# Normalising on VectorE instead of ScalarE beside two GpSimd scatters, and a third buffer on the way to the edges

**Trace summary.** One profiled execution on the slowest core, in us unless ns is written; L12 is line 12 of the kernel. 1 busy time (PEld: TensorE's weight loads), 2 busy tenths in 40 slices (PEclk: granted clock), 3 DMA queues, 4 the chain that ended last, 5 costly groups with the idle time before them and its releaser, 6 DMA issues. The chain is left out here.

```text
span 6290.9 us, 55441 instructions
## 1 busy us (share of the span) xinstructions
PE 2374.9 (38%) x13505; PEld 2061.1 (33%) x13505; DVE 3741.5 (59%) x11627; ACT 2563.0 (41%) x6011; POOL 4184.9 (67%) x3941
## 2 busy tenths in 40 slices
PE   2555555236625544223333331445100034444541
PEld 1444444224414443223333331444100023344441
DVE  4555555656646677637777775677565534545552
ACT  1344443137733333236556663455332235561110
POOL 5777777577567553177777762777377766664776
PEclk9677777667756666566666665777555556665555
DMA  3333333223344444323333333455222224435330
GB/s 85 103 104 112 108 112 105 81 77 107 101 110 118 118 122 120 94 60 121 114 105 104 115 119 97 103 131 122 92 94 90 78 92 131 133 126 125 87 75 22
DMA packets 579482, 646.80 MB, mean 103 GB/s; under 512 B 425815, under 2 KB 445915, under 8 KB 579154
## 3 DMA queue, kind: packets, MB, share of 16 engines
q1 hardware_dynamic: 453266, 523.72, 26.6%
q0 software_dynamic: 125888, 119.48, 9.3%
HBM read 314.94 MB, written 338.42 MB: 104 GB/s over the span
## 5 line engine op out<-in xcount | busy, mean ns | idle before, releaser
L1494 POOL DMA_INDIRECT second_rows<-h1n,gnn_a_src x392 | 415.5, 1060 | 255.5 <-PEq L1571 122.2
L2326 POOL DMA_INDIRECT x3t<-third_rows_x3f,gnn_b_first_to x392 | 436.1, 1112 | 214.7 <-issue 123.2
L1505 POOL DMA_INDIRECT out<-last_out,gnn_a_to x392 | 417.4, 1065 | 196.5 <-issue 123.3
L1330 POOL DMA_INDIRECT h1n<-spread_rows,gnn_a_to x392 | 402.5, 1027 | 208.2 <-issue 120.2
L1914 POOL DMA_INDIRECT cosine_rows<-x1t,gnn_b_from x392 | 421.3, 1075 | 147.7 <-issue 119.2
L1918 POOL DMA_INDIRECT cosine_rows<-x1a,gnn_b_dst x392 | 437.6, 1116 | 119.5 <-issue 119.5
L2336 POOL DMA_INDIRECT xsrc<-third_rows_x3e,gnn_b_pos x392 | 391.4, 998 | 187.3 <-issue 123.8
L1499 POOL DMA_INDIRECT first_rows<-in_x,by_dst_a_dst x392 | 426.3, 1088 | 119.5 <-issue 119.5
L2156 POOL DMA_INDIRECT heads_rows<-x2t,gnn_b_next x392 | 410.3, 1047 | 137.9 <-issue 129.1
L1494 POOL DMA_INDIRECT first_rows<-in_x,gnn_a_src x392 | 410.3, 1047 | 119.3 <-issue 119.3
L834 PE MATMUL cosine_tl_ps_o<-gnn_wy,cosine_tl_tcp 128*125 128x128 f32 (+1 forms) x968 | 190.7, 376 | 612.6 <-DVE cosine_tl_y L906 607.5
(11 more groups left out here) (554 smaller groups left out, 9955.6 us busy)
## 6 DMA issues: line engine op xcount, KB each, us to landing
first_nf_xt<-in_x SPq DMA_DIRECT2D x50, 500.0 KB
h1n<-first_nf_h1t SPq DMA_DIRECT2D x50, 500.0 KB
third_rows_no_xt<-x3t SPq DMA_DIRECT2D x50, 500.0 KB
out<-third_rows_no_outt SPq DMA_DIRECT2D x50, 500.0 KB
cosine_tl_xt<-x1t SPq DMA_DIRECT2D x36, 500.0 KB
x3t<-cosine_tl_x3t SPq DMA_DIRECT2D x36, 500.0 KB
spread_ns_xt<-in_x SPq DMA_DIRECT2D x31, 500.0 KB
x1t<-spread_ns_x1t SPq DMA_DIRECT2D x31, 500.0 KB
```

The source lines that it names most:

```text
L1330: pool.indirect_dma_start(out=m.h1n, out_offset=at(m.a_to[:, k:k + 1]), in_=rows[:, c % 3, j, :], in_offset=None, bounds_check=N - 1, oob_ ...
L1494: pool.indirect_dma_start(out=rows[:, h, j, 0:D], out_offset=None, in_=source_tables[0], in_offset=at(m.a_src[:, c * G + j:c * G + j + 1]) ...
L1505: pool.indirect_dma_start(out=source_tables[0], out_offset=at(m.a_to[:, c * G + j:c * G + j + 1]), in_=out[:, c % 2, j, :], in_offset=None ...
L2326: pool.indirect_dma_start(out=m.x3t, out_offset=at(m.b_first_to[:, k:k + 1]), in_=x3f[:, c % 2, j, :], in_offset=None, bounds_check=S + m. ...
```

**Timings so far.**

| what | value |
|---|---|
| median of 3 runs | 6282.08 us |
| the profiled execution, its time | 6292.83 us |
| the profiled execution, its span | 6290.9 us |
| busy share of the span: GpSimd, VectorE, ScalarE, TensorE | 67%, 59%, 41%, 38% |
| scatter of the spread phase, L1330, x392 | 402.5 us busy, mean 1027 ns |
| scatter of x3, L2326, x392 | 436.1 us busy, mean 1112 ns |
| scatter to the edges, L2336, x392 | 391.4 us busy, mean 998 ns |

**Reference program.**

```python
x = _layernorm(x + _L0_gnn_ref(x, ...))   # two mean aggregations with matmuls, rows scaled to length 1
x = _layernorm(x + _L1_gnn_ref(x, ...))   # cosine weights per edge
x = _layernorm(x + _L2_gnn_ref(x, ...))   # four-head attention over edges
x = _layernorm(x + _L3_gnn_ref(x, ...))   # [x, mean of neighbours] @ W + b
# _layernorm: (x - mean) / sqrt(var + 1e-5) over the 64 features
```

**Modification.** In the spread phase the first 8 of the 16 rows of a dense tile are still normalised by ScalarE, one instruction each; the last 8 are done by VectorE in two instructions over 125 x 512 elements (times scale, plus shift). The same class in the second phase is left as it was. In the third rows phase all 28 columns of a chunk are normalised by VectorE in two instructions over 128 x 1792 elements, and ScalarE keeps only the square root. The tile `x3e`, through which x3 goes to the edges, has three buffers for two; its loads are issued three chunks ahead, where it was two.

```diff
 class NodeSecond:
-    def __init__(self, nc, m, ctx, x, x1, tiles):
+    def __init__(self, nc, m, ctx, x, x1, tiles, wide=0):
...
     def keep(self, sp, k):
         sp.wait_ge(self.x1_ready, k + 1)
+        if self.wide:
+            sp.wait_ge(self.halved, k + 1)
...
     def scalar(self, act, e):
         if self.has(e - 3):
             act.wait_ge(self.var_ready, e - 2)
+            if self.wide:
+                need(act, self.halved, e - 4)
...
     def normalise(self, act, k):
-        for j in range(K):
+        for j in range(K - self.wide):
...
     def vector(self, vec, e):
         if self.has(e - 2):
             need(vec, self.x1_ready, e - 4)
+            if self.wide:
+                need(vec, self.halved, e - 4)
...
+            if self.wide:
+                part = slice(K - self.wide, K)
+                to = self.x1t[:, k % 2, part, :]
+                vec.wait_ge(self.scale_ready, k + 1)
+                need(vec, self.kept[k % 2], DMA * (k // 2))
+                done.did(vec.tensor_tensor(to, xs[:, part, :], over_cols(self.rstd[:, k % 2, part], LANES, self.wide), ALU.mult))
+                vec.tensor_tensor(to, to, over_cols(self.shift[:, k % 2, part], LANES, self.wide), ALU.add).then_inc(self.halved, 1)
...
 def spread_phase
-        head = NodeSecond(nc, m, ctx, x, m.x1t[m.slots:, :], node_tiles)
+        head = NodeSecond(nc, m, ctx, x, m.x1t[m.slots:, :], node_tiles, wide=K // 2)
...
 def third_rows_phase
-        x3e, tmp, ... = sb("x3e", [P, 2, G, D]), ...
+        x3e, tmp, ... = sb("x3e", [P, 3, G, D]), ...
...
             def load_edges_of(c):
-                need(sp, spread[c % 2], DMA * G * (c // 2))
-                sp.dma_start(x3e[:, c % 2, :, :], ...).then_inc(x3_in[c % 2], DMA)
+                need(sp, spread[c % 3], DMA * G * (c // 3))
+                sp.dma_start(x3e[:, c % 3, :, :], ...).then_inc(x3_in[c % 3], DMA)
...
-            load_edges_of(0)
-            load_edges_of(1)
+            for c in range(3):
+                load_edges_of(c)
             sp.wait_ge(x3_sent, 1)
             for c in range(NCH):
                 for e in share(outs.events, c, NCH):
                     outs.sync(sp, e)
-                if c + 2 < NCH:
-                    load_edges_of(c + 2)
+                if c + 3 < NCH:
+                    load_edges_of(c + 3)
...
         def _(act):
                 act.wait_ge(var_ready, c + 1)
+                need(act, x3_ready, c)
                 act.activation(scale[:, :], var[:, :], ACT.Sqrt, ...).then_inc(rooted, 1)
-                act.wait_ge(scale_ready, c + 1)
-                for j in range(G):
-                    ins = act.activation(x3m[:, j, :], y[:, j, :], ACT.Identity, bias=shift[:, j:j + 1], scale=scale[:, j:j + 1])
-                ins.then_inc(x3_ready, 1)
...
         def _(vec):
+                vec.wait_ge(scale_ready, c + 1)
+                need(vec, along, G * c + 1 if c else 0)
+                done.did(vec.tensor_tensor(x3m[:, :, :], y[:, :, :], over_cols(scale[:, :], P, G), ALU.mult))
+                vec.tensor_tensor(x3m[:, :, :], x3m[:, :, :], over_cols(shift[:, :], P, G), ALU.add).then_inc(x3_ready, 1)
                 vec.wait_ge(x3_ready, c + 1)
```

More of the change, by code:

```diff
@@ L591 @@
 class NodeSecond:
-    def __init__(self, nc, m, ctx, x, x1, tiles):
-        self.m, self.tiles = m, list(tiles)
+    def __init__(self, nc, m, ctx, x, x1, tiles, wide=0):
+        self.m, self.tiles, self.wide = m, list(tiles), wide
         self.count = len(self.tiles)
@@ L608, in __init__ @@
             sem("ns_var_ready"), sem("ns_rooted"), sem("ns_scale_ready"), sem("ns_x1_ready"), sem("ns_step"))
+        self.halved = sem("ns_halved")
         self.xt = sb("ns_xt", [LANES, 5, K, D])
@@ L708, in vector @@
         k = e - 3
-        done = Steps(vec, self.step, 7 * k)
+        did = 8 if self.wide else 7
+        done = Steps(vec, self.step, did * k)
         if self.has(k):
@@ L738, in vector @@
                                      op0=ALU.mult, op1=ALU.mult).then_inc(self.scale_ready, 1)
-            assert done.count == 7 * (k + 1), done.count
+            if self.wide:
[5 more added lines that the diff above has]
+                vec.tensor_tensor(to, to, over_cols(self.shift[:, k % 2, part], LANES, self.wide), ALU.add).then_inc(self.halved, 1)
+            assert done.count == did * (k + 1), done.count
 class RowsThird:
@@ L2272, in third_rows_phase @@
         pair = lambda x: [sem(x + "0"), sem(x + "1")]
-        sums_in, x2_in, kept, sent, x3_in, spread = (pair("sums_in"), pair("x2_in"), pair("kept"), pair("sent"), pair("x3_in"),
-                                                    pair("spread"))
+        sums_in, x2_in, kept, sent, x3_in, spread = (pair("sums_in"), pair("x2_in"), pair("kept"), pair("sent"),
+                                                    pair("x3_in") + [sem("x3_in2")], pair("spread") + [sem("spread2")])
         begun, step, sums_used, x2_used, var_ready, rooted, scale_ready, x3_ready, along, carried, carry_ready, edge_ready = (
@@ L2280, in third_rows_phase @@
         full, y, x3m, x3f = sb("full", [P, G, ROW2]), sb("y", [P, G, D]), sb("x3m", [P, G, D]), sb("x3f", [P, 2, G, D])
-        x3e, tmp, rden, carry_x3 = sb("x3e", [P, 2, G, D]), sb("tmp", [P, G, D]), sb("rden", [P, G, HEADS]), sb("carry_x3", [P, D])
+        x3e, tmp, rden, carry_x3 = sb("x3e", [P, 3, G, D]), sb("tmp", [P, G, D]), sb("rden", [P, G, HEADS]), sb("carry_x3", [P, D])
         st = sb("st", [P, G, nc.vector.BN_STATS_DIM])
@@ L2296, in load_edges_of @@
             def load_edges_of(c):
-                need(sp, spread[c % 2], DMA * G * (c // 2))
-                sp.dma_start(x3e[:, c % 2, :, :], slots(m.x3d)[:, chunk(c), :]).then_inc(x3_in[c % 2], DMA)
+                need(sp, spread[c % 3], DMA * G * (c // 3))
+                sp.dma_start(x3e[:, c % 3, :, :], slots(m.x3d)[:, chunk(c), :]).then_inc(x3_in[c % 3], DMA)
             load(0)
@@ L2335, in _ @@
                     k = c * G + j
[L2336 to L2339, removed]
+                    pool.indirect_dma_start(out=m.xsrc, out_offset=at(m.b_pos[:, k:k + 1]), in_=x3e[:, c % 3, j, :],
+                                            in_offset=None, bounds_check=S - 1, oob_is_err=False).then_inc(spread[c % 3], DMA)
+            for h in range(3):
+                pool.wait_ge(spread[h], DMA * G * len(range(h, NCH, 3)))
         @block.tensor
@@ L2403, in _ @@
             for c in range(NCH):
-                h = c % 2
+                h = c % 3
                 done.did(vec.tensor_tensor(tmp[:, :, :], over_cols(m.b_head[:, chunk(c)], P, G), over_rows(carry_x3[:, :], P, G), ALU.mult))
-                vec.wait_ge(x3_in[h], DMA * (c // 2 + 1))
+                vec.wait_ge(x3_in[h], DMA * (c // 3 + 1))
                 vec.tensor_tensor(x3e[:, h, :, :], x3e[:, h, :, :], tmp[:, :, :], ALU.add).then_inc(edge_ready, 1)
```

**Estimate beforehand.** Dense tiles were taken to bound the first scatter, GpSimd's scatters x3's rows, and VectorE's addition the way to the edges. Terms -32, +22 and -8 us sum to -18, 6264 us, taken as 6260, range 6230 to 6288.

**After the run.** New time over old: 0.9943, so faster.

The kernel takes 6248.07 us (median of 4 runs, 6240.81 to 6253.12), the kernel before 6286.85 us beside it (median of 4, 6267.62 to 6291.75). The ratio is 0.9943, 95% interval 0.9919 to 0.9968: 0.57% faster, some 36 us. The profiled execution has a span of 6243.9 us for 6290.9.

The account below looks back on a forecast made before the run.

Parts of the forecast that it names:

- within 0.5%: Whole kernel: time within 0.5% of the kernel before, chance 0.57; faster by over 0.5% had 0.34, slower 0.09.
- The dense tiles, of whose 16 rows VectorE takes 8: Beside the first scatter: ScalarE saves 2.7 us, VectorE delays 1.4 us; about 1.25 us a tile over 26 tiles, -32 us.
- x3's rows, normalised by VectorE in two wide steps a chunk beside a scatter: Third rows phase: two more wide steps in 13 chunks cost 27 us, the first chunk gains 5 us; +22 us.
- the first chunk: Start of x3's rows, GpSimd waiting: 9.4 us of ScalarE replaced by about 4.1 us; -5 us.
- A third buffer for x3 on its way to the edges: Way to the edges: GpSimd waits for VectorE's addition, SyncE's pacing stays, only the last chunk is freed; -8 us.
- The sum: Whole kernel: the three stages together give -18 us, 6264 us.
- The further 4 us: Dense tiles: the delay of the matmuls may partly be hidden, so 6260 us was taken for 6264.
- The strongest way to slower: Wide steps hold x3's scatters nearly their whole 2 us (+50 us), dense tiles gain nothing; about 6315 us.

**Why the prediction was right in time and way, and where its terms missed.**

**The cause of the gain.** The dense tiles, not GpSimd, set the end of the first scatter's phase, and the change shortens their loop: GpSimd waited 88.0 us for its rows, which are loaded behind the tiles, and after the change 42.2 us. With the dense tiles' part alone the kernel took 6237.57 us, the kernel before 6278.83 us beside it (ratio 0.9927, 0.9901 to 0.9953): all of the gain of the whole change (0.9943), and the normalising of x3 on VectorE alone made it slower (ratio 1.004, 1.0027 to 1.0054). The forecast of 6260 us, faster, stands beside 6248.07 us measured and within its range; the likeliest class named was "within 0.5%", and the gain of 0.57% lies just past it.

**The dense tiles, of whose 16 rows VectorE takes 8: forecast -32 us.** The mechanism held: ScalarE gives up 2.7 us a tile (5.40 to 2.75 us), and VectorE's two steps, which stand ahead of the additions that TensorE waits for, take about half of it back. The size was short: a tile gained 1.34 us (13.21 to 11.86) over 30 steps, where 1.25 us over 26 was forecast, and the scatter's pass became 41.5 us shorter. So most of what was short is the count of tiles. When only the place of VectorE's two steps was changed, to behind those additions, the tile went to 10.59 us and the kernel to a ratio of 0.9909: 1.27 us a tile, so the half that was forecast as lost was indeed lost by that place. In the run with the dense part alone the tile took 12.19 us and the pass 562.8 us, -31.5 us, so the term moves by 10 us between executions of the same code (two more gave 555.4 and 553.4 us). TensorE's granted clock goes with it: a mean of 0.75 of 2.4 GHz before, 0.85 after and 0.78 in that run, each a mixture of the two levels, 1.2 and 2.4 GHz. The windows view of before, and below it that of after (us from the start):

```profile
core 0: us, PE busy (x) PEld busy (x) DVE busy (x) ACT busy (x) POOL busy (x), PEclk, DMA share, GB/s
1380.00:1740.00 360.00, 229.02 (x1158) 154.46 (x1159) 225.00 (x795) 263.90 (x654) 223.06 (x223) 0.75 0.33 105
...
1380.00:1700.00 320.00, 220.80 (x1178) 156.99 (x1176) 260.45 (x857) 201.71 (x456) 225.68 (x222) 0.85 0.37 119
```

TensorE stood idle less after the change: from 1380 to 1740 us it waited 27.9 us for ScalarE's copies, 110.9 us before, while its wait for VectorE's additions grew from 21.0 to 69.0 us. How much of the 1.34 us the clock gave was not separated; in the run at 0.78, near the 0.75 of before, 1.02 us of it was there.

**x3's rows, normalised by VectorE in two wide steps a chunk beside a scatter: forecast +22 us.** Measured +26.4 us in the pass and -5.3 us for the first chunk, +21 us; with this part alone the kernel was slower, ratio 1.004 (1.0027 to 1.0054). The price, about 1.05 us of GpSimd's time for each 2 us step, was rightly worked out from the mean over the trace before: 26 more steps made the pass 26.4 us longer. The row beside which it was read was not the right one: the scatter of 1.63 us, shown with the step L2380, began within the step ahead of it (L2376) and ended 0.85 us after that. And it is not the width of a step that holds a scatter. Cut into 56 narrow two-tensor steps the same work cost more (1260 ns a scatter, pass 616.3 us); as 28 steps with one tensor and two numbers per partition it cost nothing in the pass (1112 ns, 558.1 us), though VectorE was busy longer; in time that kernel, ratio 0.9926 (0.9906 to 0.9945), is not told from the whole change. In these runs a scatter that begins within a wide step with two tensor inputs in SBUF is held to the end of the step, and of the scatters that began within the trains of narrow ones two of three were held to the end of their train; they end 0.84 to 0.88 us after it. The Trainium skill, page "SBUF — State Buffer", section "Who interferes with whom", has that a VectorE instruction with two SBUF inputs contends with a GpSimd instruction that reads SBUF, since its second input comes through the shared read interface, and that one with a single input outside the two-port modes does not. The traces agree, with 1.75 to 3.61 us for scatters held by the new two-tensor steps and 0.97 to 1.05 us beside the one-tensor steps. A scatter here takes its row offsets from a tile in SBUF; that this read is where the two meet is likely, and no run shows it.

**A third buffer for x3 on its way to the edges: forecast -8 us.** Measured -4.9 us in the pass, and -5.5 us (575.6 to 570.1) with the buffer alone, where the time's interval includes no change (0.9992, 0.998 to 1.0005). That the buffer was not what GpSimd waited for, as the forecast had it, was right: with the buffer alone 55.6 of 63.5 us of its waits stayed, for an addition that stands behind the output tiles in VectorE's order.

**The sum, forecast -18 us (taken as -22).** The further 4 us were taken off because the delay of TensorE's matmuls might in part be hidden; 1.27 of the 1.4 us estimated for it showed in the tile's time, so that this step came nearer to the result by luck. The interval around the measured ratio is -20 to -51 us. The changed stretches of the two traces sum to -31 us, 13 more than was forecast: 9.5 from the dense tiles, 1 from x3's rows and 5.6 between the scatter to the edges and the last phase, less 3 that the way to the edges fell short. The 5.6 us belong to no part that was shown: with the buffer alone that stretch took 74.4 us, as before (74.2), and over all eight traces it varied from 68.6 to 79.0 us. The two traces differ by 16 us more in code that is the same in both. The second phase, from its first gather to the next phase's, took 859.1 us in the trace of before, 849.6 after, and between 823.1 and 846.1 us in the six further runs, none of which changed it. So that part is the spread of single executions, and the time's ratio, not one pair of spans, decides.

**The strongest way to slower** was 6315 us, with scatters held for the whole of each step and no gain at the dense tiles. It fell at both: half of the added step time was lost (26.4 of 2 x 2.02 x 13 = 53 us), and the tiles gained. Its own terms (+50, -5 for the first chunk, -8 for the buffer) come to about 6319 us and not 6315.

**What to carry to other kernels.**

Work handed from a busy engine to one with room is worth what the loop gains, not what the engine gives up: look at which instruction of the receiving engine now comes later, and who waits for it; here a place further back in the same order was worth another 1.3 us a tile. Beside GpSimd's indirect scatters prefer a VectorE form with one tensor input and numbers per partition to two-tensor steps, even where it takes VectorE longer (6.66 us for two times 2.02 us here), as long as VectorE has room: here GpSimd's pass was 27 us shorter by it, which the time of the whole kernel did not tell apart. Before a buffer is added, read what the wait names: a wait for an addition that stands behind other work is not ended by a buffer.

**What the runs showed that was not expected.**

A held scatter ends 0.84 to 0.88 us after the step that holds it, and a wide step holds one: 54 of the 55 scatters that began within one before, 80 of 81 after. Narrow two-tensor steps back to back hold a scatter much as one long step does: a train of 28 steps of 128 x 64, 3.88 us, made one scatter last 2.94 us and the next train one of 3.61 us. Yet the chain of 28 dependent two-tensor steps (8.95 us, 0.285 us each) left the scatters at 0.97 us. Its steps wait for each other, so that by these numbers some 0.04 us lie between them; that these gaps let the scatters pass is an inference, as the chain's operation is another too. And with the dense tiles changed TensorE waited less for its inputs and was granted a higher clock in the same stage, though not always as much (0.75 before, 0.85 after, 0.78 in another execution of the same code).
